# Wide LSTM input products: two-part fp16 matmuls against float32 matmuls on data as loaded

## The edit

Each wide product is one float32 matmul per tile, with the weights and x as they were loaded: 16 matmuls a group in place of 64. The maxima, scales and parts of the four Wx pieces and of x for these products are gone, and so is the scale at the PSUM exit. A group waits only for its loads. x is loaded in five parts, the first of 8 rows; the blocks are taken in the order of their rows; one more group is in the head (13); one weight piece of the GRU is loaded later. x is still scaled in place for the second layer, now 4 rows at a time, once the groups of a block are done. A rarely entered correction path at the end makes the parts that it needs itself (its lines are cut here).

```diff
-
-FIRST_CHUNK = 1
-FIRST_BLOCKS = (0, 1, 14, 15)
-SPLIT_ORDER = FIRST_BLOCKS + tuple(range(2, 14))
+X_PARTS = ((24, 8), (32, 16), (48, 16), (0, 16), (16, 8))
...
-HEAD_GROUPS = 12
+HEAD_GROUPS = 13
...
-SPREAD_AFTER = {3: 0, 4: 2, 5: 6, 6: 7, 7: 8, 8: 9, 9: 10}
+SPREAD_AFTER = {0: 7, 1: 8, 2: 9, 3: 10, 4: 11}
+H_HIGH_AFTER = {9: 0, 10: 1, 11: 2, 12: 3}
...
-        def parts_of(s):
-
-            front = 4 * s < FRONT
-            return (front_parts if front else late_parts)[:, s % 2]
+        def first_row(s):
+
+            return (L - LSTM_WARM + s * BLOCK) % L
+
+        def blocks_at(i):
+
+            def scaled_at(s):
+                return max([(s + 1) // 2] + [n for n in range(STEPS) if last_group(s) in groups_at(n)])
+
+            return [s for s in range(BLOCKS) if scaled_at(s) == i]
...
-            chunk = L // X_CHUNKS
-
             def load_x(c):
-                sp.dma_start(xs[:, c * chunk:(c + 1) * chunk].rearrange("p l n s -> p (l n s)"),
-                             x[:, c * chunk * COLS:(c + 1) * chunk * COLS]).then_inc(loaded_x[c], 16)
+                first, count = X_PARTS[c]
+                sp.dma_start(xs[:, first:first + count].rearrange("p l n s -> p (l n s)"),
+                             x[:, first * COLS:(first + count) * COLS]).then_inc(loaded_x[c], 16)
...
-            load_x(FIRST_CHUNK)
+            load_x(0)
             for k in range(4):
                 load(k)
-            for c in X_ORDER:
+            for c in range(1, len(X_PARTS)):
                 load_x(c)
             for k in range(4):
                 load(4 + k)
-            load(LSTM_PIECES + 6)
...
@@ -463,11 +447,10 @@
                 store_group(q)
             for i in range(3):
                 bring_back(i)
-            store_group(7)
+            load(LSTM_PIECES + 6)
             for j in range(4):
-                sp.wait_ge(wx_low, j + 1)
                 load(LSTM_PIECES + j)
-            for q in range(8, HEAD_GROUPS):
+            for q in range(7, HEAD_GROUPS):
                 store_group(q)
...
             def lstm_wide(q):
 
                 s, k = GROUPS[q]
-                pe.wait_ge(wide_ready, s + 1)
+                pe.wait_ge(loaded_x[next(c for c, (row, count) in enumerate(X_PARTS) if row <= first_row(s) < row + count)], 16)
                 if q < 8:
-                    pe.wait_ge(wx_low, k + 1)
+                    pe.wait_ge(loaded[lstm_x(LSTM_ORDER[k])], 16)
                 if q < FRONT:
                     if q >= len(WIDE_BANKS):
                         pe.wait_ge(wide_taken, q - len(WIDE_BANKS) + 1)
@@ -572,12 +555,9 @@
                     pe.wait_ge(wide_taken, q)
                 for m in range(N):
                     for n in range(N):
-                        for w in range(2):
-                            for part_of_x in range(2):
-                                ins = mm(ps[:, wide_bank(q), m * WIDE_COLS:(m + 1) * WIDE_COLS],
-                                         part(lstm_x(LSTM_ORDER[k]), w)[:, n * D + m * P:n * D + (m + 1) * P],
-                                         parts_of(s)[:, n, part_of_x, :], start=m == n == w == part_of_x == 0,
-                                         stop=m == n == N - 1 and w == part_of_x == 1)
+                        ins = mm(ps[:, wide_bank(q), m * WIDE_COLS:(m + 1) * WIDE_COLS],
+                                 arena[:, lstm_x(LSTM_ORDER[k]), n * D + m * P:n * D + (m + 1) * P],
+                                 xs[:, first_row(s):first_row(s) + BLOCK, n, :], start=m == n == 0, stop=m == n == N - 1)
                 ins.then_inc(wide_mm, 1)
...
                         ps[:, wide_bank(q), m * WIDE_COLS:(m + 1) * WIDE_COLS].rearrange("p (t s) -> p t s", t=BLOCK),
-                        ACT.Identity, scale=x_sum_back[:, own, k:k + 1], bias=bias_raw[:, g * N + m:g * N + m + 1])
+                        ACT.Identity, bias=bias_raw[:, g * N + m:g * N + m + 1])
                 ins.then_inc(wide_taken, 1)
 
-            def scale_x(c, scale):
-                x_chunk = xs[:, c * chunk:(c + 1) * chunk]
-                nc.scalar.activation(x_chunk, x_chunk, ACT.Identity, scale=scale).then_inc(x_scaled, 1)
+            def scale_block(s):
+
+                act.wait_ge(state_scaled, 1)
+                act.wait_ge(wide_mm, last_group(s) + 1)
+                block_of_x = xs[:, first_row(s):first_row(s) + BLOCK]
+                nc.scalar.activation(block_of_x, block_of_x, ACT.Identity, scale=state_scale[:]).then_inc(x_scaled, 1)
...
-            chunk = L // X_CHUNKS
-            act.wait_ge(first_scaled, 1)
-            scale_x(FIRST_CHUNK, first_scale[:])
-            x_high(0)
-            x_high(1)
             act.wait_ge(loaded_small, 32)
-            wide_take(0)
-            x_high(2)
-            wide_take(1)
-            wide_take(2)
-            x_high(3)
-            for q in range(3, 7):
+            for q in range(HEAD_GROUPS):
                 wide_take(q)
-            act.wait_ge(state_scaled, 1)
-            scale_x(X_ORDER[0], state_scale[:])
-            for k in range(4):
-                wide_take(7 + k)
-                h_high_part(k)
-            wide_take(11)
+                if q in H_HIGH_AFTER:
+                    h_high_part(H_HIGH_AFTER[q])
...
-                if i in X_STEPS:
-                    if X_STEPS[i] == FIRST_CHUNK:
-                        act.wait_ge(wide_ready, len(FIRST_BLOCKS))
-                        scale_x(FIRST_CHUNK, again_scale[:])
-                    else:
-                        scale_x(X_STEPS[i], state_scale[:])
                 if i in HIGH_STEPS:
                     gru_high(HIGH_STEPS[i])
                 for q in groups_at(i):
                     wide_take(q)
+                for s in blocks_at(i):
+                    scale_block(s)
...
-            def split_wide(s):
-
-                first = (L - LSTM_WARM + SPLIT_ORDER[s] * BLOCK) % L
-                c = first // (L // X_CHUNKS)
-                pool.wait_ge(x_scaled, 1 if c == FIRST_CHUNK else X_ORDER.index(c) + 2)
-                if s >= 2:
-                    pool.wait_ge(wide_mm, last_group(s - 2) + 1)
-                if 4 * s >= FRONT:
-                    pool.wait_ge(wg_low, GRU_PIECES)
-                src = xs[:, first:first + BLOCK].rearrange("p t n s -> p n t s")
-                hi, lo = (parts_of(s)[:, :, w, :].rearrange("p n (t s) -> p n t s", t=BLOCK) for w in range(2))
-                split(src, hi, lo, wide_split, wide_ready, s + 1)
...
             def make_x1(n):
                 i = GRU_FIRST + n
                 pool.wait_ge(h_high, n + 1)
+                if i < L:
+                    pool.wait_ge(x_scaled, i // BLOCK + 1)
                 g.tensor_tensor(x1_of(n), h_lstm[:, i % 2], xs[:, (i - LSTM_WARM) % L], ALU.add).then_inc(x1_made, 1)
...
-            chain(x_largest(FIRST_CHUNK))
-            spread_largest(X_FIRST, largest[:, FIRST_CHUNK:FIRST_CHUNK + 1], 1.0)
-            read_largest(X_FIRST)
-            v.tensor_scalar(first_scale[:], two_over[:, X_FIRST:X_FIRST + 1], 2.0 ** 13, None, ALU.mult)
-            chain(v.tensor_scalar(first_back[:], pow2[:, X_FIRST:X_FIRST + 1], 2.0 ** -14, None, ALU.mult))
-            dve.sem_inc(first_scaled, 1)
-
-            piece_spread(x_weights(0), 0)
-            x_scale(0)
-            for k in range(1, 4):
-                piece_spread(x_weights(k), k)
-                x_low(k - 1)
-                x_scale(k)
-            x_largest(X_ORDER[0])
-            x_low(3)
-            x_largest(X_ORDER[1])
-            x_largest(X_ORDER[2])
+            for c in range(len(X_PARTS)):
+                x_largest(c)
...
-            v.tensor_scalar(x_sum_back[:, 1], weight_back[:, 0:4], state_back[:], None, ALU.mult)
-            v.tensor_scalar(again_scale[:], first_back[:], state_scale[:], None, ALU.mult)
...
```

More of the change, by code:

```diff
@@ L22 @@
 GRU_ROUGH = 12
-X_CHUNKS = 4
 CHUNK = 4
@@ L46 @@
 SLOTS = PIECES + SHIFT
-LSTM_X_RAW = (10, 11, 12, 13)
 LSTM_H_RAW = (8, 9, 14, 15)
@@ L66, with h_weights, x_weights @@
 WIDE_BANKS = (4, 5, 6)
-HEAD_GROUPS = 12
+HEAD_GROUPS = 13
 LATE_STEPS = (17, 18, 19, 21, 22, 23, 25, 26, 27, 29, 30, 31)
 STAGES = 4
[L73 to L78, removed]
-SPREAD_AFTER = {3: 0, 4: 2, 5: 6, 6: 7, 7: 8, 8: 9, 9: 10}
+STATES, GRU_WEIGHTS, SCALES = 0, 5, 6
+def h_weights(k): return 1 + k
+def x_weights(k): return SCALES + k
+SPREAD_AFTER = {0: 7, 1: 8, 2: 9, 3: 10, 4: 11}
+H_HIGH_AFTER = {9: 0, 10: 1, 11: 2, 12: 3}
 H_LOW_STEPS = {0: 2, 1: 3, 2: 0, 3: 1}
@@ L86 @@
 LOW_STEPS = {SCALE_STEP + 2 + j: j for j in range(GRU_PIECES)}
-X_STEPS = {0: 3, 1: 0, 2: FIRST_CHUNK}
-LATE_SPLITS = {19: 14, 22: 15}
-X_ORDER = (2, 3, 0)
 EXPONENT = 0x7F800000
@@ L140, in segments_kernel @@
         g_pre, g_gates = g_both[:, 0], g_both[:, 1]
[L143 to L147, removed]
         u = sb("u", [P, N, SEGS])
@@ L188, in segments_kernel @@
         piece_max = sb("piece_max", [P, PIECES])
[L189 to L195, removed]
```

(86 more changed lines are left out.)

## The program it belongs to

```python
# x: (2, 2048, 512) float32, h0 = cond_1024: (2, 512)
def lstm(x, h0, Wx, Wh, b):          # Wx, Wh: (512, 2048)
    xW = einsum('ntd,dg->ntg', x, Wx) + b
    def step(h, c, xw_t):
        a = xw_t + h @ Wh
        i, f, o, g = sigmoid(a0), sigmoid(a1), sigmoid(a2), tanh(a3)
        c = f * c + i * g
        return o * tanh(c), c
x = x + lstm(x, h0, ...)
def gru(x, h0, ...):
    z = sigmoid([x_t, h] @ Wz + bz); r = sigmoid([x_t, h] @ Wr + br)
    cand = tanh([x_t, r * h] @ Wh + bh)
    h_new = (1 - z) * h + z * cand    # every 4th step h_next = tanh(h_new @ Wp + bp)
x = x + gru(x, h0, ...)
```

## Baseline

| | |
|---|---|
| median of 3 runs | 1131.98 us |
| profiled execution, its own time | 1122.19 us |
| its span, slowest core (all 8) | 1120.5 us (1113.9 to 1120.5) |
| TensorE busy | 1064.8 us (95%) |
| VectorE, ScalarE, GpSimd busy | 816.8, 544.6, 244.8 us |
| granted TensorE clock, mean by core | 0.99 to 0.993 |

### Profiler output for the unedited kernel

The page is one execution under the profiler, slowest core; times in us unless marked ns, Lnnn a source line. Parts: engine busy times, 40 slices in busy tenths (PEclk is TensorE's granted clock), DMA queues, the critical chain, the costliest instruction groups (busy, mean ns, idle before and its releaser), DMA issues.

```text
span 1120.5 us, 71105 instructions; the slowest of 8 cores (1113.9 to 1120.5 us)
## 1 busy us (share of the span) xinstructions
PE 1064.8 (95%) x32476; PEld 1058.0 (94%) x32476; DVE 816.8 (73%) x2299; ACT 544.6 (49%) x1507; POOL 244.8 (22%) x507
## 2 busy tenths in 40 slices
PE   2999999999999999999999999999999999999995
PEld 1999999999999999999999999999999999999994
DVE  6967444436667678888888888888888878888885
ACT  2576466645556444444444444444444444444441
POOL 1011011011111111122222222222222222222221
PEclk9999999999999999999999999999999999999997
DMA  8986233232111111111111111111111111111100
GB/s 274 281 252 181 73 95 95 79 87 69 41 51 51 42 41 34 33 33 37 31 39 42 33 42 42 42 33 36 39 33 42 42 42 33 41 34 33 42 15 14
DMA packets 54405, 72.82 MB, mean 65 GB/s; under 512 B 3536, under 2 KB 36304, under 8 KB 51664
## 3 DMA queue, kind: packets, MB, share of 16 engines
q1 hardware_dynamic: 54096, 68.19, 20.4%
HBM read 47.20 MB, written 20.97 MB: 61 GB/s over the span
## 4 chain that ended last, share of the span: by engine, by line
PE 87%; DVE 7%; DMA 2%; issue 2%; ACT 1%; DVEq 0%; SPq 0%; ACTq 0%
PE ps L555 68%; PE ps L577 19%; DMA kept_store<-shared 2%; DVE zc L1341 1%; DVE pre L1243 1%; DVE fresh L1348 1%; DMA xs<-in_x 1%; DVE g_parts L1360 1%; ACT shared L778 1%; DVE shared L1357 1%; DVE g_both L1243 0%; DVE piece_max L1100 0%; DVE g_parts L1358 0%; ACT g_both L789 0%; ACT gates L789 0%
## 5 line engine op out<-in xcount | busy, mean ns | idle before, releaser
L555 PE MATMUL ps<-h_parts,arena 128*128 128x64 f16 (+1 forms) x11968 | 375.6, 191 | 4.0 <-DVE h_parts L1313 3.4
L555 PEld LDWEIGHTS ps<-h_parts,arena 128*128 128x128 f16 x11968 | 358.3, 98 | 4.9 <-DVE h_parts L1313 3.7
L555 PE MATMUL ps<-x_parts,arena 128*128 128x64 f16 (+1 forms) x7872 | 245.2, 192 | 1.7 <-issue 1.6
L555 PEld LDWEIGHTS ps<-x_parts,arena 128*128 128x128 f16 x7872 | 234.9, 98 | 1.8 <-issue 1.7
L1243 DVE TENSOR_REDUCE pre<-ps 128x128 f32<-128x384 f32 x336 | 182.5, 554 | 45.0 <-PE ps L555 44.9
L577 PE MATMUL ps<-g_both,arena 128*128 128x128 f16 x3328 | 192.5, 221 | 5.7 <-issue 2.1
L577 PEld LDWEIGHTS ps<-g_both,arena 128*128 128x128 f16 x3328 | 189.3, 99 | 6.3 <-issue 6.3
L1243 DVE TENSOR_REDUCE g_both<-ps 128x128 f32<-128x384 f32 (+1 forms) x286 | 153.5, 537 | 48.9 <-PE ps L555 47.6
L789 ACT ACTIVATE gates<-pre,back_half 128x128 f32<-128x128 f32 x252 | 100.2, 398 | 177.2 <-DVE pre L1243 176.9
L789 ACT ACTIVATE g_both<-g_both,back_half 128x128 f32<-128x128 f32 x176 | 70.8, 402 | 187.1 <-DVE g_both L1243 186.0
L555 PE MATMUL ps<-g_parts,arena 128*128 128x64 f16 (+1 forms) x4592 | 148.1, 192 | 10.8 <-DVE g_parts L1360 8.5
(11 more groups left out here) (124 smaller groups left out, 1014.6 us busy)
## 6 DMA issues: line engine op xcount, KB each, us to landing
shared<-kept_store SPq DMA_DIRECT2D x104, 256.0 KB, 2.9
kept_store<-shared SPq DMA_DIRECT2D x64, 256.0 KB, 2.5
arena<-in_weights SPq DMA_DIRECT2D x15, 1024.0 KB, 16.8
xs<-in_x SPq DMA_DIRECT2D x4, 1024.0 KB, 21.5
out<-shared SPq DMA_DIRECT2D x16, 256.0 KB, 2.1
h_raw<-in_h SPq DMA_DIRECT2D x1, 2.0 KB, 1.6
bias_raw<-in_biases SPq DMA_DIRECT2D x1, 16.0 KB, 2.7
```

The source lines that it names most:

```text
L555: ins = mm(slots(b)[:, 1:1 + parts, m, :], part(piece, w)[:, n * D + m * P:n * D + (m + 1) * P], state[:, n, 0:parts, :], start=first and ...
```

## Expected

The prediction took TensorE to set the time where the change acts. Its sum was 1132 - 3 (queue) + 1.5 (restart) - 3 (fewer instructions) - 1 (issue waits), about 1127 us, with a range of 1112 to 1175.

## Measured

The kernel now needs 0.56% more time.

The change makes the kernel slower: 1137.45 us (median of 6 runs, 1136.3 to 1143.49) against 1132.18 us for the kernel before in 6 runs, a ratio of 1.0056 with a 95% interval of 1.0033 to 1.0080. That is 5 to 6 us lost where 5 were forecast as a gain.

What follows compares the result with a forecast made beforehand.

Steps and rivals of the forecast that it cites:

- the sum's term for the DMA queue: In the head, the queue loses one 1 MB weight piece, so TensorE goes on near 48.4 instead of 51.46: 3 us saved.
- the early start: First group could start near 9 us instead of 23.21; little of these 14 us reaches the end.
- The restart after the first halt: TensorE, going on after standing still in the head, pays what the first group did, 5.12 against 3.57: 1.5 us lost.
- A float32 product was taken to cost what four fp16 ones cost: Wide products on TensorE: four passes expected, weight loads hidden, so a group stays near 3.57 us.
- The 3 us that fewer instructions were to save: Wide groups on TensorE: a quarter as many instructions save an estimated 0.05 us a group over 57 groups.
- the microsecond of waits for issue: On TensorE, fewer instructions may also save a microsecond of waits for issue.
- The rival of the prediction: Wide groups: float32 weight loads hide less, 0.8 us a group, 45 us over 57, about 1172 us; chance of slower 0.33.

## Afterwards

### Why the prediction was wrong

**The main cause was not in it: a store queued behind weight loads.** The step that failed is the sum's term for the DMA queue: the prediction took 3 us off because one weight piece of 1 MB leaves the front of the queue, and put what the change does further back in the same queue at nothing. There the change takes the store of the eighth wide group from ahead of the GRU weight loads to behind them, and puts one more piece in front, 5 MB in all. The store then takes 18.34 us to land. ScalarE needs its staging buffer for the twelfth group, and the first LSTM gates come behind that, so TensorE halts at 77 and 81 us, and its granted clock in 80 to 90 us is 0.67 in place of 1.00.

With nothing changed but two stores, those of the eighth and ninth group, put ahead of the weights, the kernel took 1124.79 us beside 1124.37 for the kernel before (ratio 1.0002, 0.9990 to 1.0014), where the change itself is at 1.0056 and, run again, at 1.0048. The other way round, the eighth group's store put behind four weight loads in the fp16 kernel before cost that kernel 7.8 us (1132.17 beside 1124.37).

In the traces of core 0 the products of LSTM step 1 start at 84.24 us in the change and at 78.65 with the two stores first (medians of the eight cores: 84.9 and 78.6). Of these 5.6 us, 0.9 are there from the eighth group on (47.65 against 46.77). The two groups that follow take 9.26 us against 7.24 at full clock, 2.0 us more. That makes 4.7 (5.6 less 0.9) + 2.0 = 6.7 us in the traces, and it is 5 to 6 in the times. Part of it is a second move that the prediction passed over: two weight conversions of 1.89 us on ScalarE, which the change put behind the twelfth and thirteenth group, lie between the late store and the gates. With the stores first they stand in the same place and cost nothing that the time shows; what they add behind the late store, up to 3.8 us of it, was not tried by itself.

**That the early start would bring nearly nothing was right.** The prediction said that the fifth group's result waits for the staging buffer of the first, whose store lies behind the loads, and that the eighth group would start near 48.4 us; it started at 47.65, after a halt of 8.86 us. The first group started at 12.06 us, not near 9, and the halt swallowed that difference. The first group's store took 26.38 us. The Trainium skill ("DMA: Bandwidth & Descriptors", Two DMAs through the same engine are not ordered) says that within one queue of one DMA engine descriptors start in order; by that rule a small store waits its turn behind megabytes of loads. The trace agrees: 26.38 and 18.34 us for two stores behind loads, against a median of 3.5 us over all 64 stores.

**The restart after the first halt was forecast at 1.5 us and measured 2.6**: 6.22 us for the eighth group against 3.62, with the granted clock at 0.50 from 44 to 52 us. The forecast had read it off the first group of the kernel before, 5.12 us, in whose window the granted clock is 1.00. With the head 3.8 us earlier at the eighth group (47.65 for 51.46) and 2.6 given back, the ninth starts 1.5 us earlier than before on this core (53.76 for 55.25). The medians of the eight cores are 53.0 after and 54.0 before, 1.0 us earlier, and one core is later than before (53.95 for 52.79). This term was mis-sized, and little hangs on it.

**A float32 product was taken to cost what four fp16 ones cost, which was near: 1% more. The 3 us that fewer instructions were to save did not come.** A group takes 3.60 to 3.62 us in place of 3.57, so by an estimate of 64 x 0.03 about 2 us are lost over the kernel and none won. By the traces of core 0 that accounts for the kernel with the two stores first being level with the kernel before and not faster: its step 1 starts at 78.65 us with 13 groups done, the kernel before at 76.81 with 12, so less one group of 3.60 it is 1.8 us ahead in the head, and it gives that back at the pace of the groups. There are also only half as many matmul records, not a quarter: each product is two pairs of records, at 3.60 / 32 = 113 ns a pair where an fp16 pair takes 56. The Trainium skill ("FP8 and Floating Point Precision", TensorE Precision Notes) gives true FP32 four passes; two records of twice an fp16 record's spacing agree with it in time, but the records don't show passes. And with the two stores first and four bf16 products for each float32 one (the upper halves of the same numbers, the lower ones left out), the kernel took 1123.64 us beside 1123.31, with 4096 matmul records for 2048: twice as many cost nothing that the time shows. Nor was the microsecond of waits for issue won: TensorE waited 2.4 to 5.1 us for it by core in the second profile of the change and 3.2 to 9.7 in the first, against 2.0 to 5.2 before.

**The rival of the prediction, weight loads that no longer hide and so cost 45 us, did not happen.** A float32 weight load has records of 198 ns where fp16 has 98, with half as many of them, and it hides as well. The Trainium skill ("TensorE: Matmul & The Clock Gate", Weight-path perf modes) says that fast weight load is off for FP32. The trace doesn't decide whether it was: the load records of a product add up to the same, 2 x 198 and 4 x 98 ns, and nothing came of them in the time.

### What to carry to other kernels

When a change lets work start earlier, follow it to the first buffer that it reuses, and read which transfers stand in the queue ahead of the store that frees it: each reordered load is a term of the sum, and so is each piece of work that the change puts between that buffer and the next thing that waits. Place short stores that someone waits for ahead of long loads that nobody needs yet. A halt of TensorE can be paid twice, once as idle time and once at half clock behind it: here 2.6 us behind the halt of 8.86, and 2.0 behind the second one.

### What the runs showed beyond that

- A wait in the head of 8.86 us brought the granted clock to 0.62 in its window, and halts of 0.9 and 3.0 us with one wide group between them, at 77 and 81 us, to 0.67 in theirs. The single wait of 1.53 us in the kernel before, ahead of its eighth group at 51.46 us, left the clock at 1.00, and that group took 3.73 us.
- The profiled execution of the change was the longest of its six. On its core 0 TensorE waited 9.7 us for issue in front of the recurrent products, in 20 places, 6.9 us of it from 480 us on; from 480 us on the other cores had 1.3 to 3.1 us, the cores of the second profile of the same kernel 0.2 to 2.3, those of the kernel before at most 2.1. Where this comes from is open. It is no part of the median's difference as far as the runs show, since the version with the stores first was level with the kernel before.
